# Two attention and mixture layers: blank blocks moved to GpSimd, and output projection, second routing and scattering in one block

**Profiler page.** One profiled execution on the slowest core, in us unless ns is written; L12 is line 12 of the kernel. 1 busy time (PEld: TensorE's weight loads), 2 busy tenths in 40 slices (PEclk: granted clock), 3 DMA queues, 4 the chain that ended last, 5 costly groups with the idle time before them and its releaser, 6 DMA issues. The chain is left out here.

```text
span 2355.5 us, 36749 instructions
## 1 busy us (share of the span) xinstructions
PE 1694.3 (72%) x7734; PEld 861.3 (37%) x7735; DVE 1372.2 (58%) x3153; ACT 809.5 (34%) x1693; POOL 539.6 (23%) x732
## 2 busy tenths in 40 slices
PE   2983057588888736774898989985850899999980
PEld 1452023355555523441233333322450444444430
DVE  4685037677777738875888878762650233333325
ACT  2351013577777723330555555551010011111100
POOL 2077600133320077710011110110015000000005
PEclk9996578899999957786899999997855899999995
DMA  7022543699996497966566666602106612431116
GB/s 181 16 92 103 186 143 146 162 245 257 245 240 173 122 364 252 371 253 111 83 88 88 87 86 86 87 18 65 39 5 261 238 63 93 173 125 45 40 36 205
DMA packets 224539, 334.16 MB, mean 142 GB/s; under 512 B 32496, under 2 KB 164976, under 8 KB 218224
## 3 DMA queue, kind: packets, MB, share of 16 engines
q1 hardware_dynamic: 139408, 179.13, 29.5%
q0 software_dynamic: 52224, 123.77, 19.9%
q10 hardware_dynamic: 32832, 30.42, 3.9%
HBM read 240.82 MB, written 126.22 MB: 156 GB/s over the span
## 5 line engine op out<-in xcount | busy, mean ns | idle before, releaser
L2159 DVE TENSOR_REDUCE xa_top<-xa_bank_u 128x1 f32<-128x512 f32 x512 | 330.5, 687 | 90.0 <-PE xa_bank_u L2002 83.9
L2130 ACT ACTIVATE xa_p<-xa_bank_s 128x1024 f32<-128x1024 f32 x256 | 250.4, 1022 | 251.1 <-PE xa_bank_s L2022 250.8
L2415 PE MATMUL ex_bank_h<-ex_w,ex_xT 128*128 x640 | 282.6, 595 | 0.0
L2002 PE MATMUL xa_bank_u<-xa_ks,xa_qs 96*128 96x512 bf16 x512 | 202.2, 415 | 56.4 <-DMA xa_vs<-value_rows 25.6
L1233 PE MATMUL ex_bank_gu<-wide_gate_up,ex_xT 128*128 x768 | 158.7, 330 | 45.5 <-issue 35.6
L2494 DVE TENSOR_TENSOR ex_glu<-ex_bank_h,ex_bias 128x512 f32<-128x512 f32 x40 | 27.7, 692 | 254.7 <-PE ex_bank_h L2415 254.7
L2415 PEld LDWEIGHTS ex_bank_h<-ex_w,ex_xT 128*128 128x128 f32 x640 | 119.1, 191 | 134.8 <-issue 134.8
L1991 POOL DMA_DIRECT2D attendedT<-xa_attended x128 | 62.1, 486 | 463.6 <-DVE xa_attended L2195 453.6
L2022 PE MATMUL xa_bank_s<-xa_qs,xa_ks 120*128 120x512 bf16 x512 | 157.1, 396 | 1.8 <-DMA xa_qs<-xa_topsT 1.2
L986 POOL DMA_INDIRECT mix_sorted<-rows,kept_mix_place x128 | 128.4, 1003 | 117.9 <-DVE kept_mix_place L874 69.2
L1603 POOL DMA_INDIRECT cq_got<-mix_results,kept_mix_result_place x128 | 141.0, 1102 | 38.9 <-issue 38.9
(11 more groups left out here) (339 smaller groups left out, 2918.0 us busy)
## 6 DMA issues: line engine op xcount, KB each, us to landing
ex_xs<-mix_sorted SPq DMA_DIRECT2D x192, 128.0 KB, 5.7
mix_results<-ex_ys ACTq DMA_DIRECT2D x192, 128.0 KB, 5.4
cq_raw<-in_L_ffn_w_dram SPq DMA_DIRECT2D x24, 1024.0 KB, 11.3
wT<-cq_turned_w SPq DMA_DIRECT2D x24, 1024.0 KB, 13.4
ex_w<-wT POOLq DMA_DIRECT2D x8, 2048.0 KB, 9.0
wide_gate_up<-in_L_ffn_gate_proj_dram POOLq DMA_DIRECT2D x64, 192.0 KB, 5.3
wide_gate_up<-in_L_ffn_up_proj_dram POOLq DMA_DIRECT2D x64, 192.0 KB, 6.1
wide_down<-in_L_ffn_down_proj_dram POOLq DMA_DIRECT2D x64, 192.0 KB, 7.9
```

The source lines that it names most:

```text
L2002: nc.tensor.matmul(bank_u[u % 2][:, :], qs[0:PART_ROWS, at + j * P:at + (j + 1) * P], ks[0:PART_ROWS, at:at + S], start=True, stop=True).t ...
L2130: nc.scalar.activation(p[half * QUAD + j][:, n * 2 * S:(n + 1) * 2 * S], bank_s[n][:, :], ACT.Exp).then_inc(exp_ready, 1)
L2159: nc.vector.tensor_reduce(top[:, j * HG + h:j * HG + h + 1], bank_u[u % 2][:, :], AX_X, ALU.max).then_inc(unit_used, 1)
L2415: mm = nc.tensor.matmul(bank_h[n % 2][:, half * I1:(half + 1) * I1], xT[n % 2][:, c * P:(c + 1) * P], w1[:, ds(slot * UP + (half * HC + c) ...
```

**Timings so far.**

| what | value |
|---|---|
| median of 3 runs | 2359.31 us (2355.09 to 2359.49) |
| the profiled execution: its time, its span | 2357.02 us, 2355.5 us |
| busy share: PE, DVE, ACT, POOL | 72%, 58%, 34%, 23% |
| loading and statistics | until 36.3 us |
| attention 0 with routing | 36.3 to 255.8 us |
| blank blocks, last scatters, keys and values | 255.8 to 427.4 us |
| output projection | first DMA issue at 1618.8 us, first sum at 1633.6 us, a new tile every 3.4 us |
| routing, 16 tiles in pairs | 1692 to 1764 us, a pair every 5.2 us |
| the second scattering, then the 8 experts' first weight load | 1764 us, 1810.5 us |
| one scatter on GpSimd | 0.96 us, a new one every 1.26 us |

**Task.**

```python
x = x + tanh(g_xattn[0]) * softmax_attention(layernorm(x), ctx)          # layer 0: energies from ctx, values are layernorm(x)
x = x + tanh(g_ffn[0])   * moe64_top8(layernorm(x))                      # rows sorted by expert, 64 experts, bf16
x = x + tanh(g_xattn[1]) * rotary_attention(layernorm(x), ctx) @ Wout + bout   # 32 heads of 16
x = x + tanh(g_ffn[1])   * moe8_top2(layernorm(x))                       # 8 experts, float32

# the routing of the last line
logits = x @ gate_w.T + gate_b
top_vals, top_idx = jax.lax.top_k(logits, 2)
routing = jax.nn.softmax(top_vals, axis=-1)
```

**Change tried.** The first three stages:

- `set_up` no longer loads x and ctx or takes statistics. `attend_and_route` loads the first batch of ctx, then x, then the rest of ctx. The statistics of all of x are taken after the softmax of batch 0, and batch 0 is normed behind them.
- `attend_and_route` scatters 10 of the 16 tiles instead of 12. GpSimd's first expert weight loads wait until x, ctx and the router are loaded.
- The 64 blank blocks are written by GpSimd behind the last scatters, instead of half each by SyncE and ScalarE ahead of keys and values.
- The places of the expert results are picked for 6, 6 and 4 tiles in batches 0, 1 and 2 of the keys and values, instead of 8 tiles after batch 2 and 8 after batch 3.

The later ones: `out_projection`, `route`, `finish_route` and `scatter_rows` become `project_and_route`, one block. TensorE projects batch b and turns and scores batch b - 1; VectorE adds batch b, then chooses experts and places for batch b - 1; GpSimd scatters each batch as its places are there, then writes the 8 blanks. The row copies that GpSimd made are gone, since VectorE norms straight into the kept rows.

```diff
@@ attend_and_route
+            for b in range(NB):
+                sp.dma_start(k.ctx_rows[:, b * TB * C:(b + 1) * TB * C].rearrange("p (n c) -> p n c", c=C),
+                             k.ctx[b].rearrange("(j p) c -> p j c", p=P)).then_inc(ctx_loaded[b], 16)
+                if b == 0:
+                    sp.dma_start(k.xres[:, :].rearrange("p (n h) -> p n h", h=H),
+                                 k.x.rearrange("b (j p) h -> p (b j) h", p=P)).then_inc(x_loaded, 16)
...
-                if b + 1 < NB:
-                    scatter_batch(nc, k, mix, b, k.sent)
+                scatter_tiles(nc, k, mix, b * TB, min((b + 1) * TB, EARLY_TILES), k.sent)
...
+                if b == 0:
+                    norm_all_x()
+                    norm_batch(0)
@@ scatter_last_tiles (finish_route, on SyncE and ScalarE, is gone)
+        scatter_tiles(nc, k, mix, EARLY_TILES, NT, k.sent)
+        for e in range(0, mix.experts, AT_ONCE):
+            pads = known_values(nc, mybir.EngineType.Pool, routed.pad_at[0:1, ds(e, AT_ONCE)], mix.blank - P)
+            for at in pads:
+                pool.dma_start(mix.sorted[ds(at, P), :], routed.zeros[:, :]).then_inc(pads_cleared, 16)
         pool.wait_ge(k.sent, NT * mix.chosen * 16)
+        pool.wait_ge(pads_cleared, mix.experts * 16)
@@ context_keys_values, vector
             keys.rotate(nc, k, dve, b)
+            if b < 3:
+                places.pick(nc, dve, 6 * b, 2)
             keys.split(nc, dve, b)
-            if b == 2:
-                places.pick(nc, dve, 0, 2 * TB)
-            elif b == 3:
-                places.pick(nc, dve, 2 * TB, 2 * TB)
+            if b < 3:
+                places.pick(nc, dve, 6 * b + 2, 4 if b < 2 else 2)
@@ project_and_route
+        @block.gpsimd
+            for b in range(NB):
+                pool.wait_ge(place_ready, b + 1)
+                scatter_tiles(nc, k, mix, b * TB, (b + 1) * TB, sent)
+            pool.wait_ge(pads_ready, 1)
...
+            for b in range(NB + 1):          # TensorE
...
+                for j in range(TB + 1):
+                    if b < NB and j < TB:
+                        project(b * TB + j)
+                    if b >= 1 and j < TB:
+                        turn_row((b - 1) * TB + j)
+                    if b >= 1 and j >= 1:
+                        score(b, j - 1)
+                if b >= 1:
+                    make_ranks(b)
...
+            for b in range(NB + 1):          # VectorE
+                if b >= 1:
+                    scales(b)
+                    norm_rows(b)
+                if b < NB:
+                    for j in range(TB):
+                        add(b * TB + j)
...
+                if b >= 1:
+                    choose(b, 0)
+                    choose(b, 1)
+                    make_places(b)
```

More of the change, by code:

```diff
@@ L163, in _ @@
             nc.scalar.activation(k.gates[:, :], gate_raw[:, :], ACT.Tanh).then_inc(gates_ready, 1)
[L165 to L172, removed]
 class Mixture:
@@ L579, in attend_and_route @@
         w_loaded, router_loaded = sem("w_loaded"), sem("router_loaded")
+        x_loaded, ctx_loaded = sem("x_loaded"), [sem(f"ctx_loaded{b}") for b in range(NB)]
+        x_stats_ready, x_moments_ready = sem("x_stats_ready"), sem("x_moments_ready")
         all_var_ready, all_sqrt_ready, all_scale_step = sem("all_var_ready"), sem("all_sqrt_ready"), sem("all_scale_step")
@@ L875, in make_places, with norm_all_x, norm_batch @@
                                                ALU.mult, ALU.add).then_inc(place_ready, 1)
-            dve.wait_ge(cleared, 1)
-            dve.sem_inc(before_added, 1)
-            for b in range(NB):
+            def norm_all_x():
+                dve.wait_ge(x_loaded, 16)
+                for t in range(NT):
+                    need(dve, x_moments_ready, t - TB + 1)
+                    nc.vector.bn_stats(x_stats[:, 6 * (t % TB):6 * (t % TB) + 6], k.xres[:, t * H:(t + 1) * H]).then_inc(x_stats_ready, 1)
+                    if t >= 1:
+                        dve.wait_ge(x_stats_ready, t)
+                        s = (t - 1) % TB
+                        nc.vector.bn_aggr(k.moments[:, 2 * t - 2:2 * t], x_stats[:, 6 * s:6 * s + 6]).then_inc(x_moments_ready, 1)
+                dve.wait_ge(x_stats_ready, NT)
+                nc.vector.bn_aggr(k.moments[:, 2 * NT - 2:2 * NT], x_stats[:, 6 * (TB - 1):6 * TB]).then_inc(x_moments_ready, 1)
+                dve.wait_ge(x_moments_ready, NT)
+                norm_scales_vector(dve, nc, k, all_var_ready, all_sqrt_ready, all_scale_step)
+            def norm_batch(b):
                 need(dve, bank_a_made, normed_use(b - 1, HC) if b else 0)
@@ L977, in _, with scatter_tiles @@
             nc.vector.tensor_tensor(mix.rows_at[:, :], unused[:, :], bank_d[0:1, 0:NBK], ALU.add).then_inc(table_step, 1)
-def scatter_batch(nc, k, mix, b, sent):
+def scatter_tiles(nc, k, mix, first, end, sent):
     K = mix.chosen
-    for t in range(b * TB, (b + 1) * TB):
+    for t in range(first, end):
         for c in range(K):
@@ L1032, in place @@
                                        ALU.mult, ALU.add).then_inc(self.placed, 1)
-def finish_route(nc, k, mix, tag, routed, stack, block):
-    _, _, sem = stage_memory(nc, stack, tag)
-    cleared = [sem(f"cleared{n}") for n in range(2)]
-    HALF = mix.experts // 2
-    def clear(eng, n):
-        with eng.Fori(0, HALF) as m:
-            at = eng.value_load(routed.pad_at[0:1, ds(m + n * HALF, 1)], min_val=0, max_val=mix.blank - P)
-            eng.dma_start(mix.sorted[ds(at, P), :], routed.zeros[:, :]).then_inc(cleared[n], 16)
-        eng.wait_ge(cleared[n], HALF * 16)
-    @block.sync
-    def _(sp):
-        clear(sp, 0)
-    @block.scalar
-    def _(act):
-        clear(act, 1)
 def scatter_rows(nc, k, mix, tag, stack, block):
@@ L2233, in _, with project_and_route @@
             four_groups(NB - 1)
-def out_projection(nc, k):
+def project_and_route(nc, k, mix, router_in, bias_in):
     with ExitStack() as stack:
-        sb, ps, sem = stage_memory(nc, stack, "o1")
+        sb, ps, sem = stage_memory(nc, stack, "pr")
+        E, K = mix.experts, mix.chosen
+        NBK, BLK = mix.blocks, mix.block
         U = 4
         w = sb("w", [P, HC * H], F32)
-        bias = sb("bias", [P, H], F32)
+        out_bias = sb("out_bias", [P, H], F32)
         tile = [sb(f"tile{n}", [P, HC * P], F32) for n in range(U)]
@@ new lines, in project_and_route @@
+        moments = sb("moments", [P, TB * 2], F32)
+        veps, deviation = sb("veps", [P, TB], F32), sb("deviation", [P, TB], F32)
+        rough, newton, rstd = sb("rough", [P, TB], F32), sb("newton", [P, TB], F32), sb("rstd", [P, TB], F32)
+        zeros = sb("zeros", [P, H], mix.rows_type)
+        pad_at = sb("pad_at", [1, E], I32)
+        hot = sb("hot", [P, NT * K * E], BF16)
+        rank = sb("rank", [P, NT * K], F32)
+        first_block = sb("first_block", [P, E], F32)
+        first = sb("first", [P, NT * K], F32)
@@ new lines, in project_and_route @@
+        picked = [sb(f"picked{n}", [P, NT * K * E], F32) for n in range(2)]
+        router = sb("router", [P, HC * E], F32)
+        bias = sb("bias", [P, E], F32)
+        rows = [k.rows[:, t * H:(t + 1) * H] for t in range(NT)]
+        rowT = [sb(f"rowT{n}", [P, H], F32) for n in range(2)]
+        logits = [sb(f"logits{n}", [P, E], F32) for n in range(2)]
+        best = [sb(f"best{n}", [P, 8], F32) for n in range(2)]
+        best_at = [sb(f"best_at{n}", [P, 8], U32) for n in range(2)]
+        all_best = sb("all_best", [P, NT * K], F32)
@@ new lines, in project_and_route @@
+        expert_at = sb("expert_at", [P, NT * K], F32)
+        shares = sb("shares", [P, NT * K], F32)
+        share_sum = sb("share_sum", [P, NT], F32)
+        inverse_sum = sb("inverse_sum", [P, NT], F32)
+        chosen = sb("chosen", [P, NT * E], BF16)
+        before = sb("before", [P, (NT + 1) * E], BF16)
+        region_at = sb("region_at", [1, E], F32)
+        count = sb("count", [E, 1], F32)
+        filled = sb("filled", [E, NT], F32)
+        blocks_f = sb("blocks_f", [E, 1], F32)
@@ new lines, in project_and_route @@
+        bank_a = [ps(f"bank_a{n}", [P, H]) for n in range(2)]
+        bank_l = ps("bank_l", [P, 512])
+        bank_r = ps("bank_r", [P, 512])
+        bank_c = ps("bank_c", [P, 512])
+        bank_d = ps("bank_d", [P, 512])
+        w_loaded, bias_loaded, router_loaded = sem("w_loaded"), sem("bias_loaded"), sem("router_loaded")
+        tile_loaded = [sem(f"tile_loaded{n}") for n in range(U)]
+        made, added, sum_ready = sem("made"), sem("added"), sem("sum_ready")
+        stats_ready, moments_ready = sem("stats_ready"), sem("moments_ready")
@@ new lines, in _ @@
+            sp.dma_start(out_bias[:, :], k.L1_bout.rearrange("(a n) -> a n", a=1).to_broadcast([P, H])).then_inc(bias_loaded, 16)
+            for c in range(HC):
+                sp.dma_start(router[:, c * E:(c + 1) * E], router_in[c]).then_inc(router_loaded, 16)
```

(159 more changed lines are left out.)

461 lines of the change are left out of this document (143 added, 318 removed).

**Estimate beforehand.** Barriers separate the stages, so each is bounded by its own longest chain, and the change acts on three. Gains of 59 + 5 + 47 = 111 us take 2359.3 to 2248 us, range 2228 to 2285 us.

**Effect.** Run time went down by 5.6%.

The kernel after took 2224.53 us (median of 4 runs, 2219.22 to 2230.42), the kernel before 2357.2 us beside it: ratio 0.9442, 95% interval 0.9404 to 0.9479. That is 132.7 us less, where 111 were forecast, and 3.5 us under the range.

| stretch, by the first instruction of the next one | before | after | less by |
|---|---|---|---|
| to GpSimd's first scatter beside keys and values | 255.9 | 227.7 | 28.1 |
| keys and values, to the experts' first load | 171.5 | 121.0 | 50.6 |
| 64 experts, combining, attention | 1191.4 | 1193.6 | -2.2 |
| projection, routing, scattering, to the 8 experts' first weights | 191.7 | 140.6 | 51.2 |
| 8 experts and the sum | 545.0 | 546.0 | -1.0 |

The account below looks back on a forecast made before the run.

Parts of the forecast that it names:

- the three places of the gain: Start-up 5 us, keys and values 59 us, projection with routing and scattering 47 us: 111 us gained in all.
- the merged block: Projection, routing and scattering, counted along VectorE with routing one batch behind: 1763 instead of 1810.5 us, 47 us gained.
- the moved loads: Start-up: the first 26.3 us shrink by about 20, but statistics, scales and norm delay batch 0's mixing: some 5 us gained.
- Keys and values beside the blanks: Blanks on GpSimd run beside keys and values; both chains end near 112 us instead of 171.6: 59 us gained.
- and the landing: End of keys and values: data landing after GpSimd's 106 us of scatters and blanks, both chains ending near 112 us.
- the slower case of the prediction: Merged block at clock 0.50: projecting 110 us, turning and scoring 42, tail 40; with slow blanks 2365 us; slower: 0.03.
- The slower outcome that did not come: Blanks cost GpSimd 1.67 us each, 107 us in all, keys and values keep 168 us; with clock 0.50, 2365 us; chance 0.03.

**Why the prediction was wrong.**

The direction and the three places of the gain (the start, the block of keys and values, and the merged block of projection, routing and scattering) were right, and the time fell out of the range on the fast side: 132.7 us were won, 111 forecast. In the traces of the profiled executions the first stages gained 28.1 us where 5 were forecast, the block of keys and values 50.6 where 59 were, the merged block 51.2 where 47 were, and the untouched stages lost 3.2 us: 126.6 us in all. The main cause of the measured time is work of GpSimd and of the DMA queues taken out of the way of the compute engines, in four parts:

- **64 blank blocks written by GpSimd beside keys and values, instead of by SyncE and ScalarE ahead of them: 47 us.** The block of keys and values fell from 171.5 to 121.0 us in the traces; with the blanks alone put back ahead of keys and values, the kernel took 2271.3 us instead of 2224.5.
- **Projection, second routing and scattering in one block: 51 us**, from 191.7 to 140.6 us in the traces. With all of its scatters held until the last places, the kernel took 2252.0 us, 27.4 us more, and in the traces the block took 171.2 us, 30.6 more. So 27 to 31 of the 51 us are three batches of scatters that now run under projection and routing. The rest, 20 to 24 us, would be projection and routing overlapped, the serial steps that stood between routing and scattering, and GpSimd's row copies that are gone; this part is a remainder, and no run had any of it alone.
- **10 tiles scattered in the first routing stage instead of 12: 18 us.** With this one constant changed in the kernel before, it took 2340.9 us instead of 2358.9; with it changed back to 12 in the kernel after, 2242.1 instead of 2224.5, which is 17.5 us.
- **Loads and statistics moved behind the first softmax: some 5 us**, seen in the traces alone: attention 0's first sum came at 60.0 us instead of 65.5, and batch 2's at 135.0 instead of 140.3. Where both kernels scattered 12 tiles early, the next block began at 250.9 us in the kernel after and at 255.9 us in the kernel before.

These parts were not measured so that they must sum up. The 28.1 us by which the first stages shrank are these 5.0 us and 23.1 us of the 12 tiles made 10; of the 23.1 the block of keys and values gave 6.5 us back, as it grew from 114.5 to 121.0 us with the 16 scatters more.

**The step that failed.** For the first stages the prediction counted only the moved loads, "some 5 us gained", and used the smaller number of early scatters only as a cost, 48 instead of 32 scatters on GpSimd in the next block. It never asked what ended the first routing stage. It was GpSimd: VectorE was done at 228.0 us, the last scatter at 245.6 us, and the next block began 9.9 us behind that. The stage ended 28.1 us earlier instead of 5, which is the whole miss and more: the fewer early scatters were a gain of 18 us in the time, and the prediction put that gain at nothing. GpSimd's own idle time ahead of the next block, 10.3 us put down to its own queue, looks like slack; what shows that GpSimd ended the stage is the 27.5 us that VectorE waited at the same place.

**Keys and values beside the blanks: mechanism right, a term mis-sized.** The prediction had two chains end together near 112 us, GpSimd's scatters and blanks (106 us and the landing) and keys and values (110 us); the block took 121.0. Keys and values need 111.9 us undisturbed. GpSimd's work was as counted: 48 scatters 62.3 us (61), 64 blanks 41.7 us (45). Mis-sized was the end behind it, "and the landing": 6 us in the sum, 16.9 us in the trace. After the last blank's row the DMA engines, 0.97 to 0.99 busy since 290 us, still moved 0.61 MB of blanks and 1.57 MB of key stores, some 8 us of data, and then nothing ran for 8 us more. That GpSimd's chain ends this block, and not keys and values with their stores, was shown by moving work: blanks put ahead of the scatters relieved the DMA engines and won nothing (2225.6 us), and with 8 tiles early instead of 10 the block grew by 15.7 us, while its last key stores were issued 1.9 us earlier in it.

**The moved loads: right.** 5 us were forecast, 5.0 to 5.5 came.

**The merged block: right in its sum, wrong in its bound.** The prediction counted this block along VectorE: 24 us for a batch that is projected while the batch before is routed, and 20 us for the last. The last places (the addresses of the rows to be scattered) were forecast 120 us into the block and came after 117.3; the end behind them was forecast at 24 us and took 23.3; in all 51.2 us were won instead of 47. But a batch took 26 us, and VectorE was busy for 16.6 of them, TensorE for 21.7. While TensorE projected, it set the pace: a tile every 4.77 us, which is the projection's 3.4 us and a turn and a score. Then it waited 4.3 us for VectorE's choice of experts, because its rank matmuls stand ahead of the next batch's projection, and behind this wait the next tile's projection took 6.4 us instead of 3.7. No run moved the ranks behind that projection. That the sum came out was in part luck: the two longer batches were made good by a last batch of 17.2 us instead of 20, and by 34.8 us instead of 37 from the first sum to the first places. The clock did not stay at 0.50 as the slower case of the prediction had it: over the three batches with projection its mean was 0.83 to 0.89, at 1.00 (2.4 GHz) while TensorE projected without a pause and at 0.50 (1.2 GHz) just behind the wait, and it stood at 0.50 once the projection was over.

**The slower outcome that did not come.** The prediction's way to end slower had blanks that cost GpSimd 1.67 us each, as they had on SyncE, and would have kept the block of keys and values 168 us long. They cost 0.65 us each.

**What to carry to other kernels.**

Before you price work that moves out of a stage, ask which engine ended that stage: look for the engine with no idle time before the barrier, and for the others' long wait at the same place, not at the wait of the engine itself. An engine that only sends data can be the one, when its batch takes longer (42 us of scatters) than the batch of those who feed it (37 us). Work that can stand in either of two blocks has a best split where both its own chain and the others' end together: here, of the three tried, 10 tiles, 13 us better than 8 and 18 us better than 12. And where two engines work one batch apart, look for the one instruction of the old batch that stands ahead of the new batch's work in an engine's order: here it made TensorE wait 4.3 us in each batch.

**What the runs showed of the hardware that was not expected.**

- A block that GpSimd ends with DMAs closes late. In the first routing stage the next block's first instruction came 8.8 to 9.9 us after GpSimd's last scatter in the kernels where GpSimd was last, and 1 us after VectorE's last instruction in the one kernel where GpSimd had been done for 25 us. At the end of the merged block it was 8.7 us after the last blank. At the end of keys and values it was 16.9 us after the last blank's row, 11.3 us with 8 tiles scattered early, and 15.0 us after the last scatter when the scatters came last, although the DMA engines then were only 0.09 busy from 340 to 345 us, and 0.00 after that. In the block of keys and values the last 9 to 13 us of this passed with the DMA engines still; where SyncE's key stores came last, with 12 tiles early, it was 4.4 us. The runs do not show what is done in that time, nor why it was 11 us once and 15 to 17 us the other times.
- GpSimd issued a blank block of 128 KB in 0.53 us, for the first 32, where SyncE, with a register load and a loop turn for each and ScalarE doing the same beside it, needed 1.67 us. Over all 64 it was 0.65 us each, and 0.74 us each with the blanks ahead of the scatters. The DMA engines were 0.69 busy with SyncE's and ScalarE's blanks, and 0.97 to 0.99 with GpSimd's blanks beside the value and key stores, at 326 GB/s.
